# A pooled tile less per block, two field tiles picked on TensorE, and the top layers in column halves

## The edit

It has four parts. GpSimd makes one product tile instead of two in the first unit half of layer 2 of each odd step, so 11 tiles a block and not 12, and VectorE makes the other one in an extra one-tile instruction. The two wide top layers are computed in two column halves, alternating between the lower and the upper 64 output rows. The first two field tiles of step 0 are no longer loaded from the scratch: TensorE selects them out of the transposed rows with 0/1 matrices, in PSUM, and ScalarE copies them to SBUF. And one more product of the unit (1, 0, 1) runs ahead of the unit (0, 1, 0).

```diff
@@ pool_ops
-    if g == 1:
+    if g == 1 or (layer == 2 and s % 2 == 1):
         return [(ROT - 1, 1)]
     return [(ROT - 2, 2)]
@@
-PIECES[2:4] = [(UNITS[2], 0, 2), PIECES[3], (UNITS[2], 2, 4)]
+PIECES[2:4] = [(UNITS[2], 0, 3), PIECES[3], (UNITS[2], 3, 4)]
@@
+        def rot_halves(j):
+
+            return [[x_ps[1][:, 0:BANK], x_ps[1][:, BANK:STEP]], [acc[0][:, :], top_ps[:, :, :].rearrange("p t b -> p (t b)")]][j]
@@ SyncE
-                for j in range(ROT):
+                for j in range(MADE if s == 0 else 0, ROT):
                     load_rot(s, j)
@@ VectorE, product
-                        dve.wait_ge(rot_in[s % SETS][j], 16 * (s // SETS + 1))
+                        if rot_loads(s, j) > 0:
+                            dve.wait_ge(rot_in[s % SETS][j], 16 * rot_loads(s, j))
+                        else:
+                            dve.wait_ge(rot_made, j + 1)
@@ ScalarE
+            for j in range(MADE):
+                for dh in range(DHIGH):
+                    ins = nc.scalar.activation(pick_rot[j][:, dh, :].rearrange("p (h e) -> p h e", e=SHIFT),
+                                               bass.AP(fold, DHIGH * (1 + SHIFT * j) + dh,
+                                                       [[2 * HID, P], [DHIGH, FIELDS], [DHIGH, SHIFT]]), ACT.Copy)
             ins.then_inc(pick_ready, 1)
             write_scratch(0, [1])
             squares(0)
+            for j in range(MADE):
+                act.wait_ge(rot_picked, j + 1)
+                for dh, source in enumerate(rot_halves(j)):
+                    ins = nc.scalar.activation(rot[0][:, j, dh * BANK:(dh + 1) * BANK], source, ACT.Copy)
+                ins.then_inc(rot_made, 1)
@@ TensorE
+            def pick_tile(j):
+
+                for hi in range(ROWS_HI):
+                    if hi > 0:
+                        pe.wait_ge(rot_half_picked, j + 1)
+                    for dh in range(DHIGH):
+                        rows = hi * P // ROWS_HI
+                        ins = nc.tensor.matmul(rot_halves(j)[dh][:, hi * RUN:(hi + 1) * RUN],
+                                               pick_rot[j][rows:rows + FIELDS * DHIGH, dh, :],
+                                               x0t[0][rows:rows + FIELDS * DHIGH, :], start=True, stop=True)
+                    ins.then_inc(rot_half_picked if hi == 0 else rot_picked, 1)
@@ top_h1_mm
                 for t in range(TOP1 // P):
-                    nc.tensor.matmul(top_ps[:, t, :], wt1[:, 0, t * P:(t + 1) * P], top_z[c % 2][:, 0, :],
-                                     start=True, stop=False)
-                    ins = nc.tensor.matmul(top_ps[:, t, :], wt1[0:REST + DIM, 1, t * P:(t + 1) * P],
-                                           top_z[c % 2][0:REST + DIM, 1, :], start=False, stop=True)
+                    for half in range(2):
+                        nc.tensor.matmul(top_ps[HID * half:HID * half + HID, t, :], top_half(wt1[:, 0, :], t, half),
+                                         top_z[c % 2][:, 0, :], start=True, stop=False)
+                    for half in range(2):
+                        ins = nc.tensor.matmul(top_ps[HID * half:HID * half + HID, t, :],
+                                               top_half(wt1[0:REST + DIM, 1, :], t, half),
+                                               top_z[c % 2][0:REST + DIM, 1, :], start=False, stop=True)
@@ top_h2_mm
                     for t in range(TOP1 // P):
-                        ins = nc.tensor.matmul(top_ps[:, u, :], wt2[:, t, u * P:(u + 1) * P], top_h1[:, t, :],
-                                               start=(t == 0), stop=(t == TOP1 // P - 1))
+                        for half in range(2):
+                            ins = nc.tensor.matmul(top_ps[HID * half:HID * half + HID, u, :],
+                                                   top_half(wt2[:, t, :], u, half), top_h1[:, t, :],
+                                                   start=(t == 0), stop=(t == TOP1 // P - 1))
@@ TensorE's program
                 if (layer, s) == (0, 0):
                     select_fields(0)
+                    for j in range(MADE):
+                        pick_tile(j)
                 if (layer, s, g) == (1, 0, 0):
+                    pe.wait_ge(rot_made, MADE)
```

More of the change, by code:

```diff
@@ L60 @@
 UNITS.insert(3, UNITS.pop(1))
+MADE = 2
 SELECTED = 5
@@ L189, in sem @@
             return ctx.enter_context(nc.semaphore(name))
-        fold = sb("fold", [P, HID])
+        fold = sb("fold", [P, 2 * HID])
         w0 = sb("w0", [P, T0, HID])
@@ L225, in build @@
         pick = top_h1
+        pick_rot = [top_h2, xsum[2]]
         acc = [pb(f"acc{n}", [P, BANK]) for n in range(3)]
@@ L237, in build @@
         quad_in = sem("quad_in")
+        rot_half_picked, rot_picked, rot_made = sem("rot_half_picked"), sem("rot_picked"), sem("rot_made")
         rot_in = [[sem(f"rot{n}_{j}_in") for j in range(ROT)] for n in range(SETS)]
@@ L257, in filled, with rot_loads @@
             return UNIT[key] + 1 - SELECTED
+        def rot_halves(j):
+            return [[x_ps[1][:, 0:BANK], x_ps[1][:, BANK:STEP]], [acc[0][:, :], top_ps[:, :, :].rearrange("p t b -> p (t b)")]][j]
+        def rot_loads(s, j):
+            return s // SETS + (0 if s % SETS == 0 and j < MADE else 1)
         def rows_written(s):
@@ L284, in load_rot @@
             def load_rot(s, j):
-                if j == 0:
+                if j == (MADE if s == 0 else 0):
                     sp.wait_ge(scratch_written[s % X0TS], rows_written(s))
@@ L350, in product @@
                     if READERS[s, j][1][0] == n:
-                        pool.wait_ge(rot_in[s % SETS][j], 16 * (s // SETS + 1))
+                        pool.wait_ge(rot_in[s % SETS][j], 16 * rot_loads(s, j))
                 if n >= POOL_RING:
@@ L369, in _ @@
             nc.gpsimd.memset(fold[:, :], 0.0).then_inc(fold_ready, 1)
-            for n, first in enumerate((0, -HID)):
+            for n, first in enumerate((0, -HID, HID)):
                 pool.wait_ge(fold_ready, n + 1)
                 nc.gpsimd.affine_select(out=fold[:, :], in_=fold[:, :], compare_op=ALU.not_equal, fill=1.0,
-                                        base=first, pattern=[[-1, HID]], channel_multiplier=1
+                                        base=first, pattern=[[-1, 2 * HID]], channel_multiplier=1
                                         ).then_inc(fold_ready, 1)
@@ L528, in y_out @@
                 act.dma_start(out[:, c * BLOCK:(c + 1) * BLOCK], top_y[0:1, :]).then_inc(out_written, 16)
-            act.wait_ge(fold_ready, 3)
+            act.wait_ge(fold_ready, 4)
             for n, (column, step) in enumerate(((0, DHIGH), (1, DHIGH), (0, 1), (FIELDS, 1))):
                 ins = nc.scalar.activation(pick[:, n, :].rearrange("p (h e) -> p h e", e=SHIFT),
-                                           bass.AP(fold, column, [[HID, P], [step, FIELDS], [0, SHIFT]]), ACT.Copy)
+                                           bass.AP(fold, column, [[2 * HID, P], [step, FIELDS], [0, SHIFT]]), ACT.Copy)
+            for j in range(MADE):
[3 more added lines that the diff above has]
+                                                       [[2 * HID, P], [DHIGH, FIELDS], [DHIGH, SHIFT]]), ACT.Copy)
             ins.then_inc(pick_ready, 1)
@@ L665, in top_fold01 @@
                     for layer in range(2):
-                        ins = nc.tensor.matmul(top_ps[HID * layer:HID * layer + HID, 0, :], fold[:, :],
+                        ins = nc.tensor.matmul(top_ps[HID * layer:HID * layer + HID, 0, :], fold[:, 0:HID],
                                                block_columns(layer, c, d), start=d == 0, stop=d == DLOW // 2 - 1)
@@ L678, in top_fold2, with top_half @@
                 for d in range(dims):
-                    ins = nc.tensor.matmul(top_ps[0:HID, 2, :], fold[:, :], block_columns(2, c, d),
+                    ins = nc.tensor.matmul(top_ps[0:HID, 2, :], fold[:, 0:HID], block_columns(2, c, d),
                                            start=d == 0, stop=d == dims - 1)
                 ins.then_inc(top_written, 1)
+            def top_half(weights, t, half):
+                return weights[:, t * P + HID * half:t * P + HID * half + HID]
             def top_h1_mm(c):
@@ L708, in _ @@
             pe.wait_ge(w0_ready, 1)
-            pe.wait_ge(fold_ready, 3)
+            pe.wait_ge(fold_ready, 4)
             pe.wait_ge(pick_ready, 1)
```

## The program it belongs to

```python
e = stack([tbl_0[ids[:, 0]], ..., tbl_31[ids[:, 31]]], axis=1)      # (2048, 32, 16)
x0, xk = e, e
for W in (W0, W1, W2):                                             # W0 (32,32,64), W1 and W2 (32,64,64)
    xk = relu(einsum('bmd,bhd,mhk->bkd', x0, xk, W))
    outs.append(sum(xk, axis=2))
h = concatenate(outs + [dense_ctx], axis=1)                        # (2048, 208)
h = maximum(h @ W_top1 + b_top1, 0)                                # 512
h = maximum(h @ W_top2 + b_top2, 0)                                # 256
y = h @ W_top3
```

## Baseline

| | |
|---|---|
| median of 3 runs | 1195.64 us (1195.45 to 1195.91) |
| the profiled execution, its span | 1195.66 us, 1193.9 us |
| busy: TensorE, VectorE, GpSimd, ScalarE | 1144.0, 1089.8, 980.1, 267.2 us |
| busy from 495 to 565 us: TensorE, VectorE, GpSimd | 69.68, 66.93, 61.27 us of 70 |
| GpSimd from 300 to 1100 us, gaps between gathers put down to "issue" | 87.8 us |
| granted TensorE clock over the span | 1.0 |

### Its profile

The page is one execution under the profiler, slowest core; times in us unless marked ns, Lnnn a source line. Parts: engine busy times, 40 slices in busy tenths (PEclk is TensorE's granted clock), DMA queues, the critical chain, the costliest instruction groups (busy, mean ns, idle before and its releaser), DMA issues.

```text
span 1193.9 us, 16349 instructions
## 1 busy us (share of the span) xinstructions
PE 1144.0 (96%) x6372; PEld 512.7 (43%) x6372; DVE 1089.8 (91%) x551; ACT 267.2 (22%) x464; POOL 980.1 (82%) x691
## 2 busy tenths in 40 slices
PE   1789999999999999999999999999999999999998
PEld 0233344353544435354444445445354443535444
DVE  0799998999999999998999999899999999999992
ACT  0012222122222222222222122222222222222221
POOL 7788888888888888888888888888888888885550
PEclk9999999999999999999999999999999999999999
DMA  3787655667764656766466775655776465676230
GB/s 105 240 267 253 218 170 181 200 208 240 236 207 136 208 194 233 242 199 201 152 203 217 242 242 150 197 185 204 237 241 217 139 202 190 226 242 218 57 71 1
DMA packets 106925, 231.92 MB, mean 194 GB/s; under 512 B 20096, under 2 KB 37776, under 8 KB 106848
## 3 DMA queue, kind: packets, MB, share of 16 engines
q1 hardware_dynamic: 53952, 160.70, 37.6%
q10 hardware_dynamic: 36512, 65.95, 19.1%
q0 software_dynamic: 16384, 4.23, 2.9%
HBM read 156.87 MB, written 8.40 MB: 138 GB/s over the span
## 4 chain that ended last, share of the span: by engine, by line
PE 73%; POOL 18%; issue 4%; DMA 2%; DVE 1%; ACT 0%; SPq 0%; ACTq 0%; POOLq 0%; DVEq 0%
PE acc L590 65%; POOL zp L354 9%; POOL emb L340 9%; PE top_ps L697 3%; PE top_ps L687 1%; PE acc L639 1%; DMA rot<-x_rows 1%; DVE zv L414 1%; PE top_ps L689 1%; PE top_ps L679 1%; PE top_ps L704 1%; DMA x_rows<-x0t 0%; POOL x_sum L365 0%; SPq L293 0%; ACT x_sb L498 0%
## 5 line engine op out<-in xcount | busy, mean ns | idle before, releaser
L414 DVE TENSOR_TENSOR zv<-x_ps,rot 128x2048 f32<-128x2048 f32 (+1 forms) x516 | 1072.9, 2141 | 60.4 <-PE acc L590 44.7
L590 PE MATMUL acc<-zv,w_sb 128*64 128x512 f32 x3348 | 766.4, 594 | 6.0 <-DVE zv L414 5.2
L340 POOL DMA_INDIRECT emb<-tables,idx x512 | 487.8, 953 | 140.9 <-issue 130.4
L354 POOL TENSOR_TENSOR zp<-rot,x_rep 128x1024 f32<-128x1024 f32 x125 | 433.3, 3467 | 28.7 <-DMA x_rep<-x_sb 16.2
L590 PEld LDWEIGHTS acc<-zv,w_sb 128*64 128x64 f32 x3348 | 280.4, 137 | 396.7 <-issue 306.8
L463 ACT ACTIVATE x_ps<-x_rep 128x1024 f32<-128x1024 f32 x125 | 128.9, 1031 | 353.7 <-DMA x_rep<-x_sb 201.2
L590 PE MATMUL acc<-zp,w_sb 128*64 128x512 f32 x748 | 185.9, 596 | 6.6 <-POOL zp L354 5.3
L498 ACT ACTIVATE x_sb<-acc 128x256 f32<-128x256 f32 (+1 forms) x128 | 59.3, 490 | 356.9 <-PE acc L590 356.6
L590 PE MATMUL acc<-zv,w 128*64 128x256 f32 x1024 | 120.0, 387 | 4.8 <-DVE zv L414 4.8
L590 PEld LDWEIGHTS acc<-zp,w_sb 128*64 128x64 f32 x748 | 56.0, 137 | 117.6 <-issue 78.1
L590 PEld LDWEIGHTS acc<-zv,w 128*64 128x64 f32 x1024 | 70.9, 138 | 52.1 <-issue 11.9
(11 more groups left out here) (35 smaller groups left out, 178.1 us busy)
## 6 DMA issues: line engine op xcount, KB each, us to landing
rot<-x_rows SPq DMA_DIRECT2D x256, 512.0 KB, 9.2
x_rep<-x_sb ACTq DMA_DIRECT2D x250, 256.0 KB, 5.5
quad<-x_rows SPq DMA_DIRECT2D x30, 512.0 KB
emb<-tables,idx POOLq DMA_INDIRECT x512, 4.4
x_rows<-x0t SPq DMA_DIRECT2D x122, 64.0 KB, 2.1
w_sb<-w SPq DMA_DIRECT2D x2, 512.0 KB, 4.7
wt<-w_top SPq DMA_DIRECT2D x1, 512.0 KB, 6.8
x_rows<-x0t ACTq DMA_DIRECT2D x6, 64.0 KB, 2.3
```

What stands on the lines that cost most here:

```text
L340: nc.gpsimd.indirect_dma_start(emb[s % EMBS][:, i, :], None, tables, bass.IndirectOffsetOnAxis(ap=idx[:, s, i:i + 1], axis=0)).then_inc(ga ...
L354: nc.gpsimd.tensor_tensor(out=zp[:, n % POOL_RING, 0:tiles, :], in0=rot[s % SETS][:, first:first + tiles, :], in1=bass.AP(x_rep[layer - 1] ...
L414: nc.vector.tensor_tensor(out=zv[:, n % RING, 0:tiles, :], in0=bass.AP(x_ps[slot(unit)], 0, [[STEP, P], [0, tiles], [1, STEP]]), in1=rot[s ...
L590: ins = nc.tensor.matmul(acc[bank][HID * ab:HID * ab + HID, 0:width], weights, z[:, ab * BANK + n * width:ab * BANK + (n + 1) * width], st ...
```

## On the chip

Change in run time: -1.8%.

| | before | after |
|---|---|---|
| median | 1195.58 us (1195.45 to 1195.91, 4 runs) | 1173.75 us (1173.02 to 1175.53, 4 runs) |
| ratio, 95% interval | | 0.9819 (0.9802 to 0.9836) |
| span of the profiled execution | 1193.9 us | 1173.7 us |
| one block of the middle, second top layer to second top layer | 70.77 us | 69.26 us |

The account below looks back on a forecast made before the run. GpSimd was taken to set the middle's pace by a little, and TensorE after the change; 1195.6 - 9 (GpSimd) - 4 (top layers) + 1 (VectorE) + 1 (start) is 1184.6, stated as 1184.5 us, between 1179 and 1190.5.

Parts of the forecast that it names:

- GpSimd's relief: Middle blocks: GpSimd costs 0.76 us a block; one tile less gains 9 us over some 12 blocks.
- The top layers: Both top layers in column halves: 0.1 to 0.25 us a layer, twice in 16 blocks, 3 to 8 us, 4 taken.
- the rate of half-width matmuls: Top layers: alternating halves take 0.059 us a record, so 32 take 1.87 us against 1.98 full-width.
- the switch between widths: Top layers: the switch between full and half width may fall away as well; no separate size given.
- VectorE takes over a tile: Middle blocks: about 1.2 us more work in some 3 us free; 1 us allowed for short waits.
- The start: Kernel start: first four products end 1 to 4 us later; VectorE is the bound until about 145 us; costs 0 to 1 us.
- The pick: Kernel start: selecting one operand takes TensorE 4.17 us; two more selections come before product 0 and 1.
- The product moved ahead: Kernel start: the product moved ahead of unit (0, 1, 0) fills a wait of about 2 us.

## Looking back

### Why the gain was twice the forecast

**What made the kernel faster.** Two things in every block of the middle, each of 0.75 us: GpSimd no longer sets the pace (70.77 to 70.01 us a block), and TensorE, which then does, no longer changes between half-width and full-width matmuls at the top layers (70.01 to 69.26 us). With the twelfth GpSimd tile put back alone the kernel took 1193.44 us; with the top layers put back to full width alone it took 1185.37 us; the change as a whole 1173.75 us, from 1195.58.

**The two parts need each other.** The tile alone (with the new start) gives some 10.4 us, 1195.8 to 1185.4; the half-width layers alone (also with the new start) 2.4 us, 1195.8 to 1193.4; both together 22. Where GpSimd's queue sets the block, TensorE's saving ends in a longer wait for GpSimd: its waits for GpSimd's products rose from 2.3 to 11.7 us between 300 and 1100 us when only the tile was put back, and the block stayed at 70.78 us. By themselves the half-width layers paid at the end, after the last gathers: that kernel was 0.3 us ahead of the kernel before at 910 us, and 2.3 us at its end.

**GpSimd's relief: right in its mechanism, 1.4 us short in its size.** The forecast read 0.76 us a block from the difference between a block of the middle and one behind the last gathers, and counted 12 such blocks, 9 us. Measured with one GpSimd tile less and full-width layers, the block is 70.01 us as forecast, and the twelve blocks gave 9.0 us; the gain of 10.4 us holds 1.4 us from outside them.

**The top layers: the step that failed.** The forecast took 0.1 to 0.25 us a layer for computing the two top layers in column halves, 3 to 8 us in all and 4 in the sum. They gave 1185.37 - 1173.75 = 11.6 us, 0.37 us a layer. Two readings were off. First, the rate of half-width matmuls was taken as 0.059 us a record from a row of other half-width matmuls in which 14 records had 0.82 us; the program issues 16 there, of which the row holds 14, and the 32 records of the second top layer, all in one row of 1.75 us, show 0.055. At that rate the halves cost the same as the full-width matmuls, 0.22 us for the same work, and it is not the rate that gains. Second, the switch between widths was named, but its cost was not read from any row. It shows as 0.42 us in the first pair of records at full width, where the next have 0.22, and part of it stands outside the layer's own row: the half-width matmuls behind the second layer took 7.02 us for 32 records with full-width layers and 6.87 without. A kernel that kept half width but for a quarter of the first layer and an eighth of the second took 1185.61 us, as much as one at full width throughout. That shows it: the cost is one change in and one back, 0.35 us a layer, however little runs between. Of the 0.74 us a block, 0.50 stand in the two layers' own rows and 0.24 in the rows around them, which the forecast did not look at.

What stands in the way at the change can be seen in part. With half-width layers the first two weight loads of the second top layer are made 0.43 us ahead of its first matmul, beside the matmuls before it. With full-width layers the weight loader is idle for 0.81 us, and the first load, 0.19 us long, begins only at about the end of the last half-width matmul. So it is not hidden, and its 0.19 us are about the 0.20 us lost going in. Why the load is not made ahead, no run here tells.

The Trainium skill, page "TensorEngine Tiling (Array Packing)", section "Key Properties", says that a change of the tiling mode, and not just of the tile, drains TensorE. The trace fits: 0.42 and 0.37 us where 0.22 are usual at a change of width, and no such step between the lower and the upper half.

**VectorE takes over a tile: dearer in the forecast than in fact.** 1 us was allowed for short waits of TensorE. From 215 to 1125 us TensorE was busy for 70.00 us of every 70. Ahead of that, between 40 and 300 us, it waited 7.0 us for VectorE with the tile taken over and the old start, and 6.9 us in the kernel before. So nothing was lost. But VectorE's busy time went from 66.93 to 69.36 us of 70, part of it because the block is shorter. The spare time is used up.

**The start: right in effect, wrong in its terms.** The forecast had the first four products end 1 to 4 us later, because two field tiles of step 0 are selected on TensorE, and 0 to 1 us lost in all. They ended at 38.72 us with picked tiles and 38.25 before. With all tiles loaded and the one product still moved ahead the kernel took 1173.43 us, and with the whole start of before 1173.88 us, so neither the picking nor the moved product is worth anything that shows in executions that scatter by 2 us. The pick was cheaper than assumed: its matmuls ran interleaved with the first selection, from 27.64 us on, not behind it. The product moved ahead fills its wait of 1.79 us, but the next one, 1.95 us for a selected operand, takes it back: with all tiles loaded, VectorE's next transposition comes at 68.91 us with the product moved and at 69.07 without.

**The sum, term by term:** 10.4 us for the tile instead of 9, 11.6 us for the top layers instead of 4, and 0 instead of 2 us lost by VectorE and at the start. The two gains add up to the whole by construction, as both are read against the same kernel with full-width layers; with the top layers changed first, the same two steps give 2.4 and 19.7 us. The term for the top layers accounts for 7.6 of the 10.75 us by which the forecast of 1184.5 us was too high, VectorE and the start for 2, GpSimd for 1.4; the rest, 0.25 us the other way, is rounding and the time of the kernel before, 1195.6 in the forecast and 1195.8 beside these runs.

### What to carry to other kernels

When two engines set nearly the same pace, price each part of a change against the other engine's floor: here one part alone gave 2.4 us, the other 10.4, and both 22. Before a wide matmul is set in among narrow ones, read the first record of the wide run and the first rows behind it against the steady ones. Here that difference was paid at each change, however short the run between, and keeping one width removed it without slowing the work. And when a row holds fewer records than the program issues there, take the rate from a row that holds them all.

### What was not expected of the hardware

A 128-column float32 matmul and its two 64-column halves took the same 0.22 us for 128 moving columns, with twice the instructions (in the whole kernel 6900 records against 6388 with the top layers at full width) and hardly more weight loading (562.7 us against 557.7, beside the matmuls). In the middle of the kernel the halves' weight loads were hidden: TensorE's matmuls were busy for 70.00 us of 70 beside 35.4 us of weight loads. At the end of the kernel, where TensorE had been idle before each top layer, halves saved hardly anything: the first layer took 2.00 us against 2.04, the second 1.99 against 2.06. The saving was there only with half-width work directly around the layer.

The time of the kernel now scatters more: 1173.02 to 1175.53 us, against 0.46 us before. In the slowest of the four, the profiled one, VectorE waited 0.52 and 1.20 us for field tiles near 87 us, the next transposition came at 97.41 us and the second top layer at 203.29, with a span of 1173.7 us. The profiled execution of the kernel with all tiles loaded, 1173.10 us, had neither wait; there the same two points come at 94.74 and 200.86 us, and the span is 1171.3 us. So 2.7 us of lateness at 97 us is still 2.4 us at 203 us and at the end. VectorE was busy for all 70.00 us between 145 and 215 us in both, so it had nothing with which to catch up; in the kernel before it was busy for 66.43 us there. What makes the transfers late was not looked for. It need not be the picked tiles, for the kernel with all tiles loaded scatters as well, up to 1176.48 us.
